# A block of gated delta-rule attention and a quantised FFN: last piece of an inverse, a transposing copy and the sums of key norms at other places of a hand-written slot table

## The chip, the cores and the metric

One Trainium2 chip, one core of it. The metric is the device time of one execution in microseconds (us), lower is better. The input is one sequence of 1024 tokens of width 256.

## The reference, cut to what matters

The hidden states are normalised, modulated (`h = layernorm(x) * (1 + ca) + sa`), and go through linear attention with a gated delta rule: 16 key heads, 32 value heads, 128 wide, in chunks of tokens. Of the chunk part the lines that the change touches are these:

```python
g = jnp.cumsum(g.reshape(B, H, N, chunk), axis=-1)
M = jnp.where(slow, jnp.einsum('bhnik,bhnjk->bhnij', k_beta, k) * decay, 0.0)
Ainv = jax.scipy.linalg.solve_triangular(eye + M, jnp.broadcast_to(eye, M.shape), lower=True)
v_t = Ainv @ v_beta
k_cum = Ainv @ (k_beta * jnp.exp(g)[..., None])
...
v_new = v_i - kc_i @ state
out_i = q_i * jnp.exp(g_i)[..., None] @ state + attn @ v_new
state = state * jnp.exp(g_last)[..., None, None] + jnp.einsum('bhck,bhcv->bhkv', k_dec, v_new)
```

The attention's output is normalised per head, gated with `silu(z)`, projected, multiplied by a gate `ga` of the modulation and added to `x`. Then a ternary-weight FFN follows with its own modulation (`sb`, `cb`, `gb`).

## The kernel before, in words

The kernel uses chunks of 128 tokens: 8 chunks. The 32 value heads are taken in 8 groups of 4 (with 2 key heads), so there are 64 steps of group and chunk, `SLOTS`. The program is written out in slots `s` from -10 to 64. "Slot 6" below means a slot with `s % 8 == 6`, and "slot 6 of group n" the one that prepares group n, that is `n = s // 8 + 2`. In slot `s` the engines do, interleaved by the table `SLOT`:

- C steps: the recurrence of chunk `s` (`ks`, `y`, `o`, `su`) and the output of chunk `s - 1` (`og`, `ot`, `yo`).
- J steps: what chunk `s + 1` needs that doesn't depend on the state: gate, mask and key products (`gate`, `mask`, `kq`; `nt` is the two products on VectorE), and the merges. The inverse of a 128x128 triangle is put together from four 32x32 inverses: `y4` and `x4` merge to 64, `y5` and `x5` to 128. `y4` (PE L512) reads `nt`; `x4` (PE L520, L522) reads `w4`, which VectorE copies from `y4` (L1017, L1018); ScalarE copies `x4`'s result into `xm` and `xt` (L744 to L746), and `y5` (PE L528) reads that. `z` (PE L504, ScalarE L740) is the output gate's projection, its silu on ScalarE.
- A steps: one projection tile (`p0`, `p1`), its convolution (three passes of VectorE, L953: `t0`, `t1`, `t2`), silu and transposes (`tr0`, `tr1`); and once in a group of 8 slots the steps that prepare group `n = s // 8 + 2`: `dk`, `dm`, `ln`, `ab`, `dg` in slot 1, `dexp`, `ntd` in slot 2, `qn` in slot 3, and the 32x32 inverses of all 8 chunks and 4 heads at once, row by row on VectorE (L1004, L1008), cut into 11 pieces by `INV_CUTS` and set into slots 2 to 6 by `INV_AT`.

`dm` (L966, L968) sums the squares of the keys from the diagonals; `ln` (L712, L714) makes logarithm and root of them on ScalarE, with a table load ahead of each. `ntd` (L987) makes the matrices that go by DMA through `nt_scratch` to `blk`, the inverse's input. After the last piece ScalarE makes the transposed copy `xtu` (L722, step `xt`), and SP stores `xu` and `xtu` and loads them as `xc` and `xtc`, from which POOL fills `xm` and `xt` (step `expand`, L813).

Every engine takes its instructions in the order of the table; semaphores order the engines among each other. There is no scheduler. Slots -10 to -1, the fill, have no recurrence: they prepare group 1. The lines on either side of the steps that move:

```python
SLOT = [..., "C.y", "J.mask", "J.kq", "C.ot", "C.o", "J.nt", "A.ntd", "A.dm", "A.t1", "C.su",
        "A.ln", "A.tr0", "A.xt", "J.y4", "J.z", "A.va", "J.x4", "A.ab", "C.yo", "A.vb", "J.y5", ...]
```

Of the kernel before, what the change touches and what calls it, by code (L numbers as in the profile page):

```python
# [16 lines left out]
C = 128  # L17
# [17 lines left out]
FILL = CT + 2  # L35
# [11 lines left out]
NCONST = EPS_L2 + 1  # L47

INV_CUTS = (0, 4, 7, 10, 12, 14, 16, 18, 21, 24, 27, 31)
INV_AT = {2: {"vc": 0}, 3: {"va": 1, "vb": 2, "vc": 3}, 4: {"va": 4, "vb": 5, "vc": 6}, 5: {"va": 7, "vb": 8, "vc": 9}, 6: {"va": 10}}  # L50
GROUP_AT = {1: ("dk", "dm", "ln", "ab", "dg"), 2: ("dexp", "ntd"), 3: ("qn",), 6: ("xt",)}

SLOT = ["J.expand", "C.ks", "J.gate", "A.dexp", "A.p0", "A.dk", "C.og", "A.t0", "C.y", "J.mask", "J.kq", "C.ot", "C.o", "J.nt", "A.ntd", "A.dm",
        "A.t1", "C.su", "A.ln", "A.tr0", "A.xt", "J.y4", "J.z", "A.va", "J.x4", "A.ab", "C.yo", "A.vb", "J.y5", "A.tr1", "A.t2", "A.qn",
        "A.p1", "J.x5", "A.silu", "A.dg", "A.vc", "C.rho", "C.fw"]


def steps(s):


    c = s % NC
    n = s // NC + 2
    for step in SLOT:
        kind, name = step.split(".")
        if kind == "C":
            x = s - 1 if name in ("og", "ot", "yo", "fw") else s
            if 0 <= x < SLOTS:
                yield name, x + NC
        elif kind == "J":
            if 0 <= s + 1 < SLOTS:  # L70
                yield name, s + 1 + NC
        elif name in ("p0", "p1", "t0", "t1", "t2", "silu", "tr0", "tr1"):
            x = s + FILL - (name[0] != "p") - (name[:2] == "tr")
            if 0 <= x < SLOTS:
                yield name, x + CT
        elif 1 <= n <= G:
            if name in INV_AT.get(c, ()):
                yield "inv", (n, INV_AT[c][name])
            elif name in GROUP_AT.get(c, ()):
                yield name, (n, 0)  # L80

# [17 lines left out]
def build(nc, x_in, wqkvT, wzT, wbT, waT, convT, dtb, alog, normw, woutT, w1T, w2T, w3T, c_in, wmod, consts, out):  # L99
    with ExitStack() as ctx:  # L100
# [255 lines left out]
        def _(pe):  # L356
# [21 lines left out]

            def modulation():
                pe.wait_ge(s_mod, 16)  # L380
                pe.wait_ge(s_pro["modc"], 1)
                mod_cols(range(6, 10))
                for i, n0 in enumerate((2 * D, 5 * D)):
                    for kt in range(KT):
                        m = pe.matmul(p0[:, i * D:(i + 1) * D], csil[:, kt:kt + 1].broadcast_to([P, P]),
                                      wmod_sb[:, kt, n0:n0 + D], start=(kt == 0), stop=(kt == KT - 1))
                m.then_inc(s_pro["mod"], 1)
# [70 lines left out]
            def diagonal_gates(n):  # L458
                par = n % 2
                pe.wait_ge(s_rows, 48 * n)  # L460
                pe.wait_ge(s_pro["modc0"], 2)
                pe.wait_ge(z_taken, max((n - 1) * NC + 3, NC))
                rb = rows[:, par, :].rearrange("p (h b i) -> p h b i", h=VG, b=NB)
                for hf, bk in enumerate((gb_ps, tr)):
                    if hf == 1:
                        pe.wait_ge(tr_done, 2 * (n * CT + 1) + 2)
                    for cl in range(4):
                        c = 4 * hf + cl
                        for b in range(NB):
# [118 lines left out]
            for s in slots():  # L588
                for name, i in steps(s):
                    if name in ("p0", "p1", "tr0", "tr1"):  # L590
                        tile_step(name, i)
                    elif name == "dk":
                        diagonal_keys(i[0])
                    elif name == "dg":
                        diagonal_gates(i[0])
                    elif name in ("gate", "mask", "kq", "z", "y4", "x4", "y5", "x5", "ks", "y", "o", "su", "ot", "yo"):
                        chunk_step(name, i)
                if s == -FILL:
                    gate_logits()
                if s == 1 - FILL:  # L600
                    gates()
                if s == 2 - FILL:
                    modulation()

            turn(1)
            n = 0
# [237 lines left out]
        def _(dve):  # L844
# [271 lines left out]
            for s in slots():  # L1116
# [13 lines left out]
                if s == 1 - FILL:  # L1130
                    decay()
                    gates()
                if s == 2 - FILL:
                    modulation()

            norm(1, 0)
# [11 lines left out]
            for n in range(2 * HT):  # L1148
# [19 lines left out]
                if t == HT - 1:  # L1168
                    for j in range(4):
                        c = hf * 4 + j  # L1170
# [45 lines left out]
```

## Time and profile before

| | |
|---|---|
| time, median of 3 | 1378.13 us (1377.22 to 1380.05) |
| profiled execution | 1379.65 us, span 1377.7 us |
| mean granted TensorE clock | 0.955 of 2.4 GHz |
| PE busy | 1191.9 us, 87% of the span |
| VectorE (DVE) busy | 977.4 us, 71% |
| ScalarE (ACT) busy | 930.5 us, 68% |
| GpSimd (POOL) busy | 380.7 us, 28% |

Slots have lengths of their own: slot 6 of group 6 takes 23.66 us and the slot before it 17.59 us. A slot is read here from one `gate` weight load on PE (L483) to the next. An engine with a high share is not by that what a slot waits for: each of the engines runs in order, and the wait that ends last is to be read in the timeline of that slot.

### The profile page before, as it was taken

Reading aid. Unit: us, or ns where it says so; the run is one execution under the profiler, and the core shown is the slowest. Engines: PE = TensorE matmul, PEld = TensorE weight load, DVE = VectorE, ACT = ScalarE, POOL = GpSimd, SP = SyncE. Lnnn points to the kernel's source line nnn. Section 1 sums busy time; section 2 is a strip of 40 time slices with the busy share of each in tenths; the row PEclk is TensorE's granted clock in tenths of the full one; section 3 lists DMA queues with packets and bytes.
Section 4 is the critical chain, followed back from the end, with each engine's and each line's share of the span. In section 5 each row is a group of like instructions: output and inputs, shape, how many; then the busy total and the mean of one; then the engine's idle time right before and its main releaser. Section 6 shows DMA issues by size and latency. Waiting matters only on the chain. (4 is left out here: it accounts for less than half of the span.)

```text
span 1377.7 us, 27253 instructions
## 1 busy us (share of the span) xinstructions
PE 1191.9 (87%) x9577; PEld 819.7 (59%) x9646; DVE 977.4 (71%) x2629; ACT 930.5 (68%) x2365; POOL 380.7 (28%) x281
## 2 busy tenths in 40 slices
PE   5857899899989998999989998999899998886587
PEld 4424566666656666666656665666666665665444
DVE  4685689567974799568956796579856894566476
ACT  4657777687767777777767777777678767453221
POOL 0002233233323133333322333323233332232100
PEclk9888999999999999999999999999999999998889
DMA  4014010401022100401040104010131004300000
GB/s 140 23 46 85 9 39 9 81 25 39 9 70 40 36 9 12 82 25 39 9 83 23 39 9 83 26 39 9 32 67 17 17 1 78 110 1 0 1 1 31
DMA packets 131110, 51.57 MB, mean 37 GB/s; under 512 B 103296, under 2 KB 123584, under 8 KB 130976
## 3 DMA queue, kind: packets, MB, share of 16 engines
q1 hardware_dynamic: 130976, 49.83, 15.9%
q8 instruction: 79, 1.29, 0.4%
q14 instruction: 55, 0.45, 0.1%
HBM read 35.99 MB, written 13.83 MB: 36 GB/s over the span
## 5 line engine op out<-in xcount | busy, mean ns | idle before, releaser
L824 POOL TENSOR_TENSOR rho<-msq,half 128x4 f32<-128x4 f32 x64 | 65.3, 1020 | 767.3 <-DVE msq L1052 767.3
L953 DVE SCALAR_TENSOR_TENSOR acc<-raw,cw,acc 128x1024 f32<-128x1024 f32 x192 | 246.8, 1285 | 6.3 <-ACT acc L674 4.1
L432 PE MATMUL l<-hT,wp 128*128 128x512 f32 x476 | 236.8, 622 | 15.9 <-ACT acc L674 6.0
L432 PEld LDWEIGHTS l<-hT,wp 128*128 128x128 f32 x476 | 89.4, 200 | 85.5 <-issue 77.3
L581 PE MATMUL p<-wo,ogT 128*128 128x256 f32 x512 | 129.0, 395 | 0.8 <-ACT ogT L764 0.8
L504 PE MATMUL gb_ps<-wz,hT 128*128 128x512 f32 x256 | 127.0, 618 | 0.0
L813 POOL TENSOR_TENSOR xt<-xtc,cst 128x512 f32<-128x512 f32 x64 | 125.7, 1964 | 0.0
L1065 DVE TENSOR_TENSOR yacc<-p,yacc 128x256 f32<-128x256 f32 x64 | 27.2, 425 | 117.9 <-PE p L581 117.1
L820 POOL TENSOR_TENSOR qe<-kq,qe 128x512 f32<-128x512 f32 x64 | 101.5, 1586 | 31.9 <-ACT qe L730 31.9
L673 ACT ACTIVATE raw<-l 128x512 f32<-128x512 f32 x119 | 70.7, 594 | 58.3 <-PE l L432 58.0
L1004 DVE TENSOR_TENSOR prod<-blk,xu 128x126 f32<-128x126 f32 (+35 forms) x488 | 100.1, 246 | 12.9 <-DMA blk<-nt_scratch 6.0
L692 ACT ACTIVATE v<-tr,kabs 128x128 f32<-128x128 f32 x244 | 69.7, 372 | 57.4 <-PE tr L443 57.4
L549 PE MATMUL p<-r,xt 128*128 128x128 f32 x448 | 67.8, 298 | 44.2 <-DVE r L1029 44.2
L813 POOL TENSOR_TENSOR xm<-xc,cst 128x512 f32<-128x512 f32 x64 | 81.3, 1271 | 87.4 <-DMA xc<-x_scratch 80.7
L549 PEld LDWEIGHTS p<-r,xt 128*128 128x128 f32 x448 | 59.9, 205 | 74.5 <-issue 74.2
L759 ACT ACTIVATE r<-o_ps 128x128 f32<-128x128 f32 x256 | 67.6, 284 | 53.2 <-PE o_ps L559 53.2
L581 PEld LDWEIGHTS p<-wo,ogT 128*128 128x128 f32 x512 | 93.1, 192 | 13.9 <-ACT ogT L764 1.0
L1008 DVE TENSOR_TENSOR xu<-xu,prod 128x126 f32<-128x126 f32 (+35 forms) x488 | 100.3, 247 | 0.5 <-DVE prod L1004 0.2
L559 PE MATMUL o_ps<-y,at 128*128 128x128 f32 x512 | 96.3, 278 | 0.4 <-ACT y L754 0.4
L1036 DVE TENSOR_TENSOR yd<-y,wdec 128x512 f32<-128x512 f32 x56 | 67.8, 1211 | 38.5 <-ACT y L754 38.3
L1029 DVE SCALAR_TENSOR_TENSOR r<-p,glob,v 128x128 f32<-128x128 f32 x224 | 63.1, 344 | 43.7 <-PE p L539 42.1
L558 PE MATMUL o_ps<-st,qe 128*128 128x128 f32 x448 | 88.9, 280 | 0.0
(227 smaller groups left out, 2605.0 us busy)
## 6 DMA issues: line engine op xcount, KB each, us to landing
wp<-wqkvT SPq DMA_DIRECT2D x64, 128.0 KB, 2.2
wz<-wzT SPq DMA_DIRECT2D x8, 512.0 KB, 4.7
nt_scratch<-xtu SPq DMA_DIRECT2D x8, 512.0 KB, 5.0
blk<-nt_scratch SPq DMA_DIRECT2D x8, 512.0 KB, 3.3
wo<-woutT SPq DMA_DIRECT2D x8, 512.0 KB, 3.5
x_scratch<-xu SPq DMA_DIRECT2D x8, 384.0 KB, 5.0
xt_scratch<-xtu SPq DMA_DIRECT2D x8, 384.0 KB, 5.4
xc<-x_scratch SPq DMA_DIRECT2D x8, 384.0 KB, 4.6
```

The lines of the kernel that those rows point to most:

```text
L432: m = pe.matmul(proj_bank(a, hf)[:, :], wp[:, kt, t, :], hT[:, kt, hf * 512:hf * 512 + 512], start=(kt == 0), stop=(kt == KT - 1))
L504: m = pe.matmul(gb_ps[:, :], hT[:, kt, tok(c)], wz[:, kt, :], start=(kt == 0), stop=(kt == KT - 1))
L549: m = pe.matmul(p0[:, h * C:(h + 1) * C], xt[:, ring, h, :], r[:, h, :] if c else v[:, par, c, h, :], start=True, stop=True)
L558: pe.matmul(o_ps[:, h * C:(h + 1) * C], qe[:, ring, h, :], st[:, c % 2, h, :], start=True, stop=False)
L559: m = pe.matmul(o_ps[:, h * C:(h + 1) * C], at[:, ring, h, :], y[:, h, :], start=(c == 0), stop=True)
L581: m = pe.matmul(p1[:, 0:D], ogT[:, h, :], wo[:, h, :], start=(h == 0), stop=(h == VG - 1))
L673: act.activation(raw[:, a % 2, 3 + hf * 512:3 + (hf + 1) * 512], src, ACT.Copy)
L813: pool.tensor_tensor(dst.rearrange("p h (a b) -> p h a b", a=NB), src[:, c * VG:(c + 1) * VG, :].unsqueeze(2).broadcast_to([P, VG, NB, B]) ...
L820: pool.tensor_tensor(pairs(qe[:, ring, :, :]), q4, pairs(qe[:, ring, :, :]), ALU.mult).then_inc(qe_ready, 1)
L953: dve.scalar_tensor_tensor(out=acc[:, a % 2, :], in0=raw[:, a % 2, k:k + S], scalar=cw[:, col, k:k + 1], in1=acc[:, a % 2, :], op0=ALU.mul ...
L1004: dve.tensor_tensor(p3s[i], blk[:, j, a:b].unsqueeze(2).broadcast_to([P, b - a, j + 1]), xu[:, j, 0:j + 1].unsqueeze(1).broadcast_to([P, b ...
L1008: dve.tensor_tensor(xu[:, a:b, 0:j + 1], xu[:, a:b, 0:j + 1], p3s[i], ALU.subtract).then_inc(inv_step, 1)
```

## The change

Three groups of steps are moved in the table. The last piece of the inverse (piece 10) goes from `va`, behind `y4`, to a new step `v0`, ahead of `nt`. `ntd` goes ahead of `nt` too. `xt` (the copy `xtu`), `dm` and `ln` go from ahead of `y4` to behind it: `dm` just behind `y4`, `xt` and `ln` behind `z` and ahead of `x4`. In the fill the modulation's second half goes from slot -8 to the ends of slots -5 (PE) and -4 (VectorE), with waits that keep the banks free for it, and the first group's inverse (`INV_FIRST`) starts in slot -5 with three pieces where it started in slot -6 with one.

```diff
@@ -47,11 +47,12 @@
 NCONST = EPS_L2 + 1
 
 INV_CUTS = (0, 4, 7, 10, 12, 14, 16, 18, 21, 24, 27, 31)
-INV_AT = {2: {"vc": 0}, 3: {"va": 1, "vb": 2, "vc": 3}, 4: {"va": 4, "vb": 5, "vc": 6}, 5: {"va": 7, "vb": 8, "vc": 9}, 6: {"va": 10}}
+INV_AT = {2: {"vc": 0}, 3: {"va": 1, "vb": 2, "vc": 3}, 4: {"va": 4, "vb": 5, "vc": 6}, 5: {"va": 7, "vb": 8, "vc": 9}, 6: {"v0": 10}}
+INV_FIRST = {3: {"va": 0, "vb": 1, "vc": 2}, 4: {"va": 3, "vb": 4, "vc": 5}, 5: {"va": 6, "vb": 7, "vc": 8}, 6: {"v0": 9, "va": 10}}
 GROUP_AT = {1: ("dk", "dm", "ln", "ab", "dg"), 2: ("dexp", "ntd"), 3: ("qn",), 6: ("xt",)}
 
-SLOT = ["J.expand", "C.ks", "J.gate", "A.dexp", "A.p0", "A.dk", "C.og", "A.t0", "C.y", "J.mask", "J.kq", "C.ot", "C.o", "J.nt", "A.ntd", "A.dm",
-        "A.t1", "C.su", "A.ln", "A.tr0", "A.xt", "J.y4", "J.z", "A.va", "J.x4", "A.ab", "C.yo", "A.vb", "J.y5", "A.tr1", "A.t2", "A.qn",
+SLOT = ["J.expand", "C.ks", "J.gate", "A.dexp", "A.p0", "A.dk", "C.og", "A.t0", "C.y", "A.v0", "A.ntd", "J.mask", "J.kq", "C.ot", "C.o", "J.nt",
+        "A.t1", "C.su", "A.tr0", "J.y4", "A.dm", "J.z", "A.va", "A.xt", "A.ln", "J.x4", "A.ab", "C.yo", "A.vb", "J.y5", "A.tr1", "A.t2", "A.qn",
         "A.p1", "J.x5", "A.silu", "A.dg", "A.vc", "C.rho", "C.fw"]
 
 
@@ -74,8 +75,9 @@
             if 0 <= x < SLOTS:
                 yield name, x + CT
         elif 1 <= n <= G:
-            if name in INV_AT.get(c, ()):
-                yield "inv", (n, INV_AT[c][name])
+            pieces = (INV_FIRST if n == 1 else INV_AT).get(c, {})
+            if name in pieces:
+                yield "inv", (n, pieces[name])
             elif name in GROUP_AT.get(c, ()):
                 yield name, (n, 0)
 
@@ -378,6 +380,7 @@
 
             def modulation():
                 pe.wait_ge(s_mod, 16)
+                pe.wait_ge(dtmp_ready, 2)
                 pe.wait_ge(s_pro["modc"], 1)
                 mod_cols(range(6, 10))
                 for i, n0 in enumerate((2 * D, 5 * D)):
@@ -458,7 +461,8 @@
             def diagonal_gates(n):
                 par = n % 2
                 pe.wait_ge(s_rows, 48 * n)
-                pe.wait_ge(s_pro["modc0"], 2)
+                if n > 1:
+                    pe.wait_ge(s_pro["modc0"], 2)
                 pe.wait_ge(z_taken, max((n - 1) * NC + 3, NC))
                 rb = rows[:, par, :].rearrange("p (h b i) -> p h b i", h=VG, b=NB)
                 for hf, bk in enumerate((gb_ps, tr)):
@@ -476,6 +480,7 @@
                 g, c = divmod(u, NC)
                 par, ring = g % 2, u % 2
                 if name == "gate":
+                    pe.wait_ge(s_pro["modc0"], 2)
                     pe.wait_ge(s_rows, 48 * g)
                     pe.wait_ge(z_taken, u)
                     if c == 3 and g < G:
@@ -599,7 +604,7 @@
                     gate_logits()
                 if s == 1 - FILL:
                     gates()
-                if s == 2 - FILL:
+                if s == -5:
                     modulation()
 
             turn(1)
@@ -1130,7 +1135,7 @@
                 if s == 1 - FILL:
                     decay()
                     gates()
-                if s == 2 - FILL:
+                if s == -4:
                     modulation()
 
             norm(1, 0)
```

The names in the rows below are those of the text above; line numbers of the changed kernel are 5 higher on VectorE and ScalarE. First VectorE in slot 6 of group 6 (`w` is `w4`, `acc` a convolution, `st` the state), before, from `yd` (the C step `y`) to `w4`:

```order
L1036 TENSOR_TENSOR yd<-y,wdec 128x512
L1083 TENSOR_TENSOR nt<-kq_ps,at 128x512
L1085 TENSOR_TENSOR at<-kq_ps,at 128x512
L953 SCALAR_TENSOR_TENSOR acc<-raw,cw,acc 128x1024
L1045 SCALAR_TENSOR_TENSOR st<-st,glob,p 128x128 x4
L1017 TENSOR_SCALAR w<-l 32x4x32
L1018 TENSOR_SCALAR w<-l 32x4x32
L1004 TENSOR_TENSOR prod<-blk,xu 128x56 x2
L1008 TENSOR_TENSOR xu<-xu,prod 128x2x28 x2
L1004 TENSOR_TENSOR prod<-blk,xu 128x58
L1004 TENSOR_TENSOR prod<-blk,xu 128x29
L1008 TENSOR_TENSOR xu<-xu,prod 128x2x29
```

and after the change, from the same `yd`:

```order
L1041 TENSOR_TENSOR yd<-y,wdec 128x512
L1009 TENSOR_TENSOR prod<-blk,xu 128x56 x2
L1013 TENSOR_TENSOR xu<-xu,prod 128x2x28 x2
L1009 TENSOR_TENSOR prod<-blk,xu 128x58
L1009 TENSOR_TENSOR prod<-blk,xu 128x29
L1013 TENSOR_TENSOR xu<-xu,prod 128x2x29
L1013 TENSOR_TENSOR xu<-xu,prod 128x29
L1009 TENSOR_TENSOR prod<-blk,xu 128x30 x2
L1013 TENSOR_TENSOR xu<-xu,prod 128x30 x2
L1009 TENSOR_TENSOR prod<-blk,xu 128x31
L1013 TENSOR_TENSOR xu<-xu,prod 128x31
L1088 TENSOR_TENSOR nt<-kq_ps,at 128x512
```

The 14 instructions of piece 10 stood behind `nt`, `at`, a convolution, `st` and `w4`; now they stand between `yd` and `nt`.

Next ScalarE in slot 1 of a group, before, from the squares (step `o`) to the copies of `x4`:

```order
L759 ACTIVATE r,osum<-o_ps 128x128 x4
L712 ACT_TABLE_LOAD
L712 ACTIVATE lnk<-kraw,cst 128x16
L714 ACT_TABLE_LOAD
L714 ACTIVATE kabs<-lnk 128x16
L700 ACTIVATE ktok<-tr 128x4x128
L740 ACT_TABLE_LOAD
L740 ACTIVATE zt<-gb_ps 128x512
L744 ACTIVATE xm<-l 32x4x32
L745 ACTIVATE xt<-l 32x4x32
L746 ACTIVATE xt<-l 32x4x32
```

and after:

```order
L764 ACTIVATE r,osum<-o_ps 128x128 x4
L705 ACTIVATE ktok<-tr 128x4x128
L745 ACT_TABLE_LOAD
L745 ACTIVATE zt<-gb_ps 128x512
L717 ACT_TABLE_LOAD
L717 ACTIVATE lnk<-kraw,cst 128x16
L719 ACT_TABLE_LOAD
L719 ACTIVATE kabs<-lnk 128x16
L749 ACTIVATE xm<-l 32x4x32
L750 ACTIVATE xt<-l 32x4x32
L751 ACTIVATE xt<-l 32x4x32
```

The logarithm and root with their two table loads stood ahead of the copy of `tr0` and the silu of `z`; now they stand behind them, and the three copies of `x4` behind both. Further on in the same slot of ScalarE, from the copy of `x5` to the exponentials of slot 2, after the change:

```order
L754 ACTIVATE xt<-l 64x4x64
L690 ACT_TABLE_LOAD
L690 ACTIVATE kq<-acc 128x1024
L735 ACT_TABLE_LOAD
L735 ACTIVATE qe<-gb_ps 128x512
L722 ACTIVATE xtu<-xtu 128x1024
```

where before there stood one table load less:

```order
L749 ACTIVATE xt<-l 64x4x64
L685 ACTIVATE kq<-acc 128x1024
L730 ACT_TABLE_LOAD
L730 ACTIVATE qe<-gb_ps 128x512
L717 ACTIVATE xtu<-xtu 128x1024
```

The table load ahead of the silu (now L690) is new: the table in place is the exponential's. There are 7 of these, one for each of groups 2 to 8.

## Rows read from the trace of the kernel before

**Rows 1.** The page, part 1: busy us, share of the span, instructions.
```profile
PE 1191.9 (87%) x9577; PEld 819.7 (59%) x9646; DVE 977.4 (71%) x2629; ACT 930.5 (68%) x2365; POOL 380.7 (28%) x281
```

**Rows 2.** Waits of PE, in total, times, longest (us).
```profile
PE l L528 <- ACT xt L746: 33.8, 16, 4.2
```

**Rows 3.** Slot 6 windows: us; busy PE, PEld, DVE, ACT, POOL; clock; DMA, GB/s.
```profile
1125.88:1147.83 21.95, 15.75 (x119) 12.26 (x119) 14.61 (x50) 14.38 (x33) 7.11 (x5) 0.87 0.24 54
sum 166.93, PE 129.98 PEld 89.31 DVE 104.70 ACT 107.46 POOL 63.43; mean PE 18.57 PEld 12.76 DVE 14.96 ACT 15.35 POOL 9.06
```

**Rows 4.** Windows: a slot 5, a slot 1, the fill during the inverse.
```profile
813.27:830.86 17.59, 16.92 (x126) 11.69 (x126) 17.27 (x56) 13.76 (x37) 6.18 (x4) 1.00 0.05 13
739.42:760.69 21.27, 19.41 (x289) 13.55 (x289) 13.56 (x29) 16.80 (x35) 4.14 (x5) 1.00 0.05 14
76.38:110.35 33.97, 19.15 (x51) 9.83 (x50) 33.79 (x135) 16.02 (x40) 0.00 (x0) 0.80 0.04 12
```

**Rows 5.** Timeline, slot 5 of group 6: start us, duration us, instruction.
```profile
821.93 1.98 PE L504 MATMUL gb_ps<-wz,hT 128*128 128x512 f32 x4
...
824.12 0.60 ACT L740 ACTIVATE zt<-gb_ps 128x512 f32<-128x512 f32 x1
...
826.34 0.68 PE L528 MATMUL l<-xm,nt 128*64 128x64 f32 x8
```

**Rows 6.** Timeline, slot 6 of group 6, with idle time and its releaser in brackets.
```profile
835.99 1.77 DVE L1036 TENSOR_TENSOR yd<-y,wdec 128x512 f32<-128x512 f32 x1
...
837.17 1.72 POOL L820 TENSOR_TENSOR qe<-kq,qe 128x512 f32<-128x512 f32 x1
...
837.68 0.68 DVE L1083 TENSOR_TENSOR nt<-kq_ps,at 128x512 f32<-128x512 f32 x1
...
839.60 0.45 PE L512 MATMUL l<-xm,nt 128*32 128x32 f32 x16
...
841.97 0.34 DVE L1004 TENSOR_TENSOR prod<-blk,xu 128x56 f32<-128x56 f32 x2
...
842.08 0.19 PE L520 MATMUL l<-w,xt 128*32 128x32 f32 x1
...
843.88 1.96 ACT L722 ACTIVATE xtu<-xu 128x1024 f32<-128x1024 f32 x1 [3.04 <-DVE xu L1008]
...
848.65 1.07 PE L528 MATMUL l<-xm,nt 128*64 128x64 f32 x8 [4.19 <-ACT xt L746]
```

**Rows 7.** Timeline, ScalarE and TensorE in slot 1 of group 6.
```profile
748.87 1.28 ACT L712 ACT_TABLE_LOAD   x1
...
751.90 0.58 ACT L700 ACTIVATE ktok<-tr 128x512 f32<-128x512 f32 x1
...
752.16 0.19 PE L520 MATMUL l<-w,xt 128*32 128x32 f32 x1 [0.90 <-DVE w L1018]
...
754.42 0.27 ACT L744 ACTIVATE xm<-l 32x128 f32<-32x128 f32 x1
...
755.29 0.68 PE L528 MATMUL l<-xm,nt 128*64 128x64 f32 x8 [0.76 <-ACT xt L746]
```

**Rows 8.** Timeline, slot 2 of group 6.
```profile
764.61 0.61 ACT L754 ACTIVATE y<-p 128x512 f32<-128x512 f32 x1
...
765.36 0.46 PE L558 MATMUL o_ps<-st,qe 128*128 128x128 f32 x2
...
777.34 0.26 DVE L1004 TENSOR_TENSOR prod<-blk,xu 128x16 f32<-128x16 f32 x2 [0.69 <-issue]
```

**Rows 9.** Timeline of VectorE in the fill.
```profile
51.62 0.69 DVE L931 COPY gab<-p 128x512 f32<-128x512 f32 x1 [5.11 <-PE p L385]
...
54.01 0.69 DVE L943 SCALAR_TENSOR_TENSOR gab<-r,yd 128x512 f32<-128x512 f32 x1
...
67.76 2.60 DVE L953 SCALAR_TENSOR_TENSOR acc<-raw,cw,acc 128x1024 f32<-128x1024 f32 x2
76.38 0.26 DVE L1004 TENSOR_TENSOR prod<-blk,xu 128x16 f32<-128x16 f32 x2 [6.02 <-DMA blk<-nt_scratch]
```

## The prediction

> **What bounds the kernel now.** The page first: PE is busy for 87% of the span [rows 1], so a change pays only where PE stands idle or runs at the lower clock. Then the waits of PE: the second longest pair in its list is `y5` on the copies of `x4` by ScalarE, 33.8 us in 16 waits, the longest 4.2 [rows 2]. Then windows from one `gate` load to the next. A slot 5 takes 17.59 us, with PE busy for 16.92 [rows 4]; the seven slots 6 take 166.93 us, 21.95 the last, so that the first six average (166.93 - 21.95) / 6 = 24.16 us, 6.6 more than slot 5. The granted clock is 0.87 in the last and 1.00 in slot 5, which means stretches at 1.2 GHz in place of 2.4 [rows 3, 4].
>
> The timeline of slot 6 tells why. VectorE gets to piece 10 of the inverse at 841.97; ScalarE idles for 3.04 us until it ends at 843.88, copies `xtu` for 1.96, then loads a table, makes the silu of `z`, and only then copies `x4`. `y5` starts at 848.65 after 4.19 us of idle PE, and its matmuls take 1.07 us in place of 0.68, since the clock has fallen [rows 5, 6]. Slot 1 takes 21.27 us with clock 1.00; its idle stretches are 0.90 ahead of `x4` and 0.76 ahead of `y5` [rows 4, 7].
>
> **Slot 6 after.** I replay group 6. `yd` takes 1.77 us, to 837.76. POOL's instruction of 1.72 us starts at 837.17, and `yd` is not done before; `nt` at 837.68 runs through POOL's in its usual 0.68 [rows 6]. I read this as: VectorE with two operands in SBUF and POOL take turns, and `nt`, which reads PSUM, is exempt. Piece 10 is of the first kind, and no row shows one beside POOL's work; I take it as blocked until POOL is done at 837.17 + 1.72 = 838.89. It then needs 843.88 - 841.97 = 1.91 us, so `nt` starts at 840.8, 3.1 later than before. The string from `nt` to `x4` on PE is 842.08 - 837.68 = 4.40 us long, all VectorE [rows 6]. So:
>
> - `y4`: `nt` done at 841.5, start 841.6 where it was 839.60. PE idles 2.0.
> - `x4`: 840.8 + 4.4 = 845.2.
> - ScalarE: `z` starts on PE 0.4 after `y4`, at 842.0; the silu follows 824.12 - 821.93 = 2.19 later [rows 5], ends at 844.8; the copy `xtu` takes 1.96, to 846.8; from the first copy of `x4` to `y5` it is 755.29 - 754.42 = 0.87 [rows 7]. `y5` at 847.7.
> - PE allows `y5` a little earlier: in slot 5 `z` ends at 821.93 + 1.98 = 823.91, `x4` follows at once and `y5` is at 826.34, 2.4 later; so 845.2 + 2.4 = 847.6.
>
> `y5` comes 0.95 us earlier, and the idle time lies in two pieces, 2.0 and about 1.1, that the 4.19 are not. I therefore let the clock stay up. From `y5` to the slot's end a slot 5 takes 830.86 - 826.34 = 4.52 us [rows 4, 5]. The new slot is 847.7 - 830.86 + 4.52 = 21.4 us against 24.16: 2.8 less, in six slots 16.8. The last, without the projection's work at its end, had 21.95; I take 1.6. Sum 18.4 us less.
>
> The Trainium skill, "SBUF — State Buffer", section "Who interferes with whom", says that a VectorE instruction with two SBUF inputs contends with a GpSimd instruction that reads SBUF, and that the one that comes second blocks fully; the rows on `yd` and `nt` agree, and it would make piece 10 wait as I assume. That is the rule that speaks against this place for the piece: without it `nt` would start 1.1 us earlier.
>
> **Slots 1 and 2 after.** Moving `dm` behind `y4` takes two instructions of VectorE out of the string to `x4`, and the 0.90 of idle PE ahead of `x4` goes. It doesn't help, since `y5` waits for ScalarE. There the silu ends at z's start + 2.19 + 0.60: `z` starts at 749.28 (0.37 behind `y4`), so 752.1. Now `ln` follows: from its first table load to the next instruction 751.90 - 748.87 = 3.03 us [rows 7]. The copies of `x4` start at 755.1 in place of 754.42, `y5` at 756.0 in place of 755.29: 0.7 later. PE idles some 2.2 us there.
>
> Then `ln` leaves the exponential's table, and the silu of slot 1 needs a load that it did not need: 1.28 us [rows 7]. From there ScalarE has no idle time (the row of `y` has no bracket, nor has any row before it back to the silu of slot 1): `y` ends at 764.61 + 0.61 = 765.22, and PE starts `o`, which needs it, at 765.36, without slack [rows 8]. So 0.7 + 1.28, some 2.0 us of delay, reach PE; the string from `y` to `x4` in slot 2 holds `yd`, `nt`, `at`, `ntd` and the rest in both orders, and gives nothing back. `ntd` done earlier starts the DMA to `blk` earlier: VectorE idles 0.69 us ahead of piece 0 at 777.34 [rows 8], so the gain lies between nothing and 0.7; most of it falls where PE doesn't wait, and I take 0.2. Net 1.8 a group, in seven 12.4 us more.
>
> The Trainium skill, "ScalarE: Activation LUTs", section "What ACT_TABLE_LOAD costs", puts a drain of 1.38 us beside the load of 1.28. No drain shows between the load and the activation in this trace: the load at 748.87 and all of `ln` fit into 3.03 us. With it the sum would be 7 * 1.38 = 9.7 us worse.
>
> **The fill.** VectorE waited 5.11 us for the modulation at 51.62, then worked on it for 54.01 + 0.69 - 51.62 = 3.1 us, and waited 6.02 us for `blk` at 76.38; from there to the end of the inverse it is busy for 33.79 of 33.97 us [rows 4, 9]. After: two convolution passes (2.60 us [rows 9]) go into the wait for `blk`, -2.6; the chain to `blk` is some 0.5 shorter, since the modulation is gone from it; and 3.1 of modulation fall into the busy stretch. Sum 0: -2.6 - 0.5 + 3.1. PE's part of the modulation hides in its idle time, 19.15 of 33.97 us busy [rows 4]. Bounds: -3 (all 3.1 hidden) to +2.
>
> **Sum.** -18.4 + 12.4 + 0 = -6.0 us; on the profiled execution's 1379.65 this gives 1373.65. The runs' median is 1.5 below that execution, so 1378.13 - 6.0 = 1372.1 us, 0.44% faster. A change under 0.2% (2.8 us) can't be told from none here.
>
> **Rivals.**
>
> *More gain.* Piece 10 isn't blocked by POOL, or the delay in slots 1 and 2 is smaller than 1.8. Unblocked, `y5` in slot 6 comes at 846.6, 1.1 earlier, in seven groups 7.7: 1364.4. For it: no row shows an inverse instruction beside POOL's. Against: `yd` is of the same kind. If only `y5`'s 0.7 counted in slot 1 and the table load hid, the gain would grow by 9 as well: 1363. Chance 0.2.
>
> *Slower: the clock falls nevertheless.* PE idles 2.0, 1.1 and 0.2 us within 8 us of slot 6, and if that is enough for a fall in each of the six slots, the price is what it is now: the stretch behind `y5` averages 24.16 - 17.78 = 6.38 us against 4.52, where 17.78 is `y5`'s place in the slot (848.65 - 830.86): 1.86 a slot, 11.2 in all, 1383.3, 0.38% slower. It decides from five falls on ((6.0 + 2.8) / 1.86 = 4.7), in slots 6 or, with the new 2.2 us of idle, in slots 1. For it: even in the last slot 6 the clock is at 0.87 on average [rows 3]. Against: slot 1 has 1.66 us of idle in two pieces at clock 1.00 [rows 4, 7]. Chance 0.15.
>
> *No change.* Slots 1 and 2 cost about a microsecond more a group, or the gain in slot 6 stays at the 0.95 of `y5` in some groups: 1375.5 to 1381. Chance 0.2. The drain of the Trainium skill ("ScalarE: Activation LUTs", above) would by itself give 1372.1 + 9.7 = 1381.8; I give it 0.02 of this chance, as `ln`'s 3.03 us leave no room for it.
>
> My forecast has 0.45.
>
> **From this the numbers.** Likeliest 1372.1; its own range, 1368 to 1375. The range of 8 in 10 takes in the more-gain case down to 1362 and the clock case to 1383. Faster by over 0.2% (under 1375.4): 0.45 + 0.2 and little of the rest, 0.66. Within: 0.16. Slower: 0.18.
>
> **What the profile after would show.** Right: slot 6 windows of 21 to 21.7 us with clock 1.00; piece 10's first instruction stretched or started near the end of POOL's; PE's wait for `x4`'s copies in slot 6 gone, new waits of `y4` on `nt` (2 us) and `x4` on `w4` (1); slot 1 windows up by 0.7, slot 2 windows up by 1.2, 7 table loads more; `y5` in slot 1 waiting 2.2 us; the first `gate` at 109.7 as before. Wrong: clock under 0.95 in slots 6, slots 1 and 2 unchanged, or a first `gate` moved by more than 2 us.

## The result and the profile after

| | before | after |
|---|---|---|
| time, median | 1378.47 us (1376.92 to 1380.05, 6 runs) | 1370.88 us (1367.37 to 1373.97, 6 runs) |
| ratio | | 0.995, 95% interval 0.9932 to 0.9968 |
| profiled execution | 1379.65 us, span 1377.7 | 1373.97 us, span 1372.1 |
| granted clock, mean | 0.955 | 0.964 |
| seven slots 6 | 166.93 us | 143.01 us |
| seven slots 1 | 149.85 us | 159.80 us |
| seven slots 2 | 124.4 us | 131.15 us |

The kernel is 0.5% faster, 1370.9 us against the 1372.1 predicted. The sum holds two misses that nearly cancel: slots 6 gave 23.9 us in place of 18.4, and slots 1 and 2 took 16.7 in place of 12.4. That the total comes so close is in part luck. The two profiled executions differ by 5.7 us and the medians by 7.6, as the profile of the changed kernel is of the slowest of its six runs. Lines of the changed kernel are 5 higher than those of before on VectorE, ScalarE and POOL and on most of PE: `y4` is L517, `x4` L525, `y5` L533, `o` L563.

The busy times on the page after, as in [rows 1]:

```profile
PE 1193.7 (87%) x9646; PEld 816.9 (60%) x9646; DVE 988.0 (72%) x2629; ACT 941.5 (69%) x2372; POOL 374.8 (27%) x281
```

and the waits of PE, as in [rows 2] (in total, times, longest, in us):

```profile
PE l L533 <- ACT xt L751: 18.5, 9, 2.4
PE l L525 <- DVE w L1023: 15.2, 27, 1.2
PE l L517 <- DVE nt L1088: 11.2, 7, 1.7
PE o_ps L563 <- ACT y L759: 7.1, 7, 1.0
```

The wait of `y5` on the copies of `x4` fell from 33.8 us in 16 waits to 18.5 in 9, and its longest from 4.2 to 2.4. Two kinds of waits are new, `y4` on `nt` and `o` on `y`. That of `x4` on `w4` has moved: before it was 16.4 us in 22 waits, among them some 1.2 us in most slots 1; now there is none in the slots 1 and one of 1.22 in each slot 6.

Windows of slot 6 after, group 6, the last one and the sum of the seven, as in [rows 3] (us; busy PE, PEld, DVE, ACT, POOL; clock; DMA share, GB/s):

```profile
828.43:849.11 20.68, 16.99 (x128) 11.73 (x127) 15.97 (x50) 15.38 (x36) 7.88 (x6) 1.00 0.20 39
...
1122.42:1141.36 18.94, 15.22 (x120) 11.61 (x119) 15.99 (x50) 13.28 (x32) 6.16 (x4) 0.91 0.13 25
sum 143.01, PE 117.14 PEld 81.93 DVE 111.89 ACT 105.55 POOL 53.34; mean PE 16.73 PEld 11.70 DVE 15.98 ACT 15.08 POOL 7.62
```

All of the first six take 20.68 us, the clock at 1.00. Their PE is busy for 16.99 us, 0.07 more than in a slot 5 [rows 4]; the rest above 17.6 is idle time. This slot starts with its `gate` at 828.39. Here is slot 6 of group 6 in the timeline (start us, duration us, instruction; in brackets the idle time ahead and its releaser), beside [rows 6]:

```profile
833.52 1.76 DVE L1041 TENSOR_TENSOR yd<-y,wdec 128x512 f32<-128x512 f32 x1
...
834.70 1.72 POOL L825 TENSOR_TENSOR qe<-kq,qe 128x512 f32<-128x512 f32 x1
...
835.21 1.41 DVE L1009 TENSOR_TENSOR prod<-blk,xu 128x56 f32<-128x56 f32 x2
...
836.53 0.33 DVE L1013 TENSOR_TENSOR xu<-xu,prod 128x56 f32<-128x56 f32 x2
...
837.96 0.19 DVE L1013 TENSOR_TENSOR xu<-xu,prod 128x31 f32<-128x31 f32 x1
838.07 0.69 DVE L1088 TENSOR_TENSOR nt<-kq_ps,at 128x512 f32<-128x512 f32 x1
...
838.91 0.45 PE L517 MATMUL l<-xm,nt 128*32 128x32 f32 x16 [1.71 <-DVE nt L1088]
...
841.30 0.60 ACT L745 ACTIVATE zt<-gb_ps 128x512 f32<-128x512 f32 x1 [1.62 <-PE gb_ps L509]
...
841.80 1.96 ACT L727 ACTIVATE xtu<-xu 128x1024 f32<-128x1024 f32 x1
...
842.49 0.19 PE L525 MATMUL l<-w,xt 128*32 128x32 f32 x1 [1.22 <-DVE w L1023]
...
843.78 0.27 ACT L749 ACTIVATE xm<-l 32x128 f32<-32x128 f32 x1
...
844.79 0.68 PE L533 MATMUL l<-xm,nt 128*64 128x64 f32 x8
```

The first product of piece 10 (two instructions) takes 1.41 us until POOL's instruction ends at 834.70 + 1.72 = 836.42; the one behind it needs 0.33. `nt` follows at 838.07, and PE idles 1.71 ahead of `y4` and 1.22 ahead of `x4`. ScalarE does the silu of `z`, then `xtu` for 1.96, then the copies of `x4`, and `y5` follows at 844.79 without an idle row. The clock stays up: `y5` takes 0.68 us where it took 1.07.

Slot 1 after, groups 3 and 8, as windows (columns as above):

```profile
290.94:314.15 23.21, 20.83 (x290) 14.53 (x289) 13.66 (x29) 16.76 (x35) 4.13 (x5) 0.93 0.04 12
...
1029.17:1050.87 21.70, 19.32 (x290) 13.51 (x289) 13.65 (x29) 16.81 (x35) 4.12 (x5) 1.00 0.01 2
sum 159.80, PE 141.74 PEld 97.97 DVE 95.57 ACT 117.34 POOL 28.91; mean PE 20.25 PEld 14.00 DVE 13.65 ACT 16.76 POOL 4.13
```

and what stands ahead of `y5` on ScalarE and PE in group 6, beside [rows 7], with `y5` of group 3 as the first row and that of group 8 as the last:

```profile
307.15 1.06 PE L533 MATMUL l<-xm,nt 128*64 128x64 f32 x8 [2.38 <-ACT xt L751]
...
747.31 0.60 ACT L745 ACTIVATE zt<-gb_ps 128x512 f32<-128x512 f32 x1 [0.39 <-PE gb_ps L509]
...
747.92 1.28 ACT L717 ACT_TABLE_LOAD   x1
749.22 0.31 ACT L717 ACTIVATE lnk<-kraw,cst 128x16 f32<-128x16 f32 x1
749.54 1.28 ACT L719 ACT_TABLE_LOAD   x1
...
751.96 0.68 PE L533 MATMUL l<-xm,nt 128*64 128x64 f32 x8 [2.38 <-ACT xt L751]
...
1045.47 0.68 PE L533 MATMUL l<-xm,nt 128*64 128x64 f32 x8 [2.38 <-ACT xt L751]
```

In each of the seven slots 1 `y5` waits for 2.38 us, as the table loads and `ln` now stand ahead of the copies of `x4`. In group 8 (and in 2) the slot takes 21.70 and 21.60 us, 0.7 more than the usual 20.94. Group 2 had 22.34 before, with a wait of 1.2 us early in the slot that is gone, so its slot got shorter. In groups 3, 4, 5 and 7 the clock falls behind the wait of `y5`, to 0.93 in the window: those slots take 23.2 to 24.7 (in group 4's 24.67 there is also an early wait of 1.2 us that the slot had before, as 1.3). In groups 3 and 7 `y5` itself already takes 1.06 and 1.02 us; in 4 and 5 it takes 0.68, and the fall comes behind it.

Slot 2 of group 6 after, beside [rows 8]:

```profile
756.43 1.28 ACT L690 ACT_TABLE_LOAD   x1
...
762.70 0.61 ACT L759 ACTIVATE y<-p 128x512 f32<-128x512 f32 x1
...
763.45 0.46 PE L563 MATMUL o_ps<-st,qe 128*128 128x128 f32 x2 [1.01 <-ACT y L759]
...
763.97 1.21 DVE L992 TENSOR_TENSOR xtu<-blk,xtu 128x1024 f32<-128x1024 f32 x1
```

The new table load at 756.43 delays `y`, and PE waits 1.01 us for it where it waited for nothing. A slot 2 takes 18.73 us, 17.77 before.

### The profile page after: what moved, and what is told of

Its sections match the earlier page's. It is cut to its first block, busy times and chain, and to the rows that moved or that the text cites. A ratio compares the mean times of both kernels' runs of the same rounds, so it can differ in the third digit from the quotient of the medians.

```text
span 1372.1 us, 27336 instructions
## 1 busy us (share of the span) xinstructions
PE 1193.7 (87%) x9646; PEld 816.9 (60%) x9646; DVE 988.0 (72%) x2629; ACT 941.5 (69%) x2372; POOL 374.8 (27%) x281
## 4 chain that ended last, share of the span: by engine, by line
PE 49%; DVE 26%; ACT 11%; issue 9%; DMA 1%; ACTq 0%; DVEq 0%; POOL 0%
PE p L586 8%; PE l L435 7%; PE gb_ps L509 5%; DVE prod L1009 4%; DVE acc L958 4%; DVE xu L1013 4%; PE p L554 3%; PE o_ps L563 3%; PE tr L446 3%; PE kq_ps L503 3%; PE o_ps L564 3%; DVE r L1034 2%; PE l L533 2%; PE p L571 2%; ACT L735 2%
## 5 line engine op out<-in xcount | busy, mean ns | idle before, releaser
L958 DVE SCALAR_TENSOR_TENSOR acc<-raw,cw,acc 128x1024 f32<-128x1024 f32 x192 | 251.8, 1312 | 7.1 <-ACT acc L679 4.8
L818 POOL TENSOR_TENSOR xt<-xtc,cst 128x512 f32<-128x512 f32 x64 | 120.9, 1888 | 0.0
L1009 DVE TENSOR_TENSOR prod<-blk,xu 128x126 f32<-128x126 f32 (+35 forms) x488 | 107.4, 261 | 3.8 <-DMA blk<-nt_scratch 2.7
L825 POOL TENSOR_TENSOR qe<-kq,qe 128x512 f32<-128x512 f32 x64 | 100.6, 1572 | 21.8 <-ACT qe L735 21.8
L764 ACT ACTIVATE r<-o_ps 128x128 f32<-128x128 f32 x256 | 67.8, 285 | 52.7 <-PE o_ps L564 52.7
L563 PE MATMUL o_ps<-st,qe 128*128 128x128 f32 x448 | 89.8, 283 | 7.1 <-ACT y L759 7.1
```

Of the source, the lines that this page charges most:

```text
L563: pe.matmul(o_ps[:, h * C:(h + 1) * C], qe[:, ring, h, :], st[:, c % 2, h, :], start=True, stop=False)
L818: pool.tensor_tensor(dst.rearrange("p h (a b) -> p h a b", a=NB), src[:, c * VG:(c + 1) * VG, :].unsqueeze(2).broadcast_to([P, VG, NB, B]) ...
L825: pool.tensor_tensor(pairs(qe[:, ring, :, :]), q4, pairs(qe[:, ring, :, :]), ALU.mult).then_inc(qe_ready, 1)
L958: dve.scalar_tensor_tensor(out=acc[:, a % 2, :], in0=raw[:, a % 2, k:k + S], scalar=cw[:, col, k:k + 1], in1=acc[:, a % 2, :], op0=ALU.mul ...
L1009: dve.tensor_tensor(p3s[i], blk[:, j, a:b].unsqueeze(2).broadcast_to([P, b - a, j + 1]), xu[:, j, 0:j + 1].unsqueeze(1).broadcast_to([P, b ...
```

## The experiments

All times are medians, the ratios against the kernel before, run beside each on the same chip; medians of different experiments can be of different chips. "Slots 1", "2" and "6" are the seven slots of each kind, read from `gate` to `gate`. The diffs show the part of the table that changes.

**1. `dm` and `ln` back in their place, all else as in the change.**

```diff
-..., "J.nt", "A.t1", "C.su", "A.tr0", "J.y4", "A.dm", "J.z", "A.va", "A.xt", "A.ln", "J.x4", ...
+..., "J.nt", "A.dm", "A.t1", "C.su", "A.ln", "A.tr0", "J.y4", "J.z", "A.va", "A.xt", "J.x4", ...
```

> Undoes one part of the change: dm and ln go back to their old places (dm behind nt, ln ahead of tr0), all the rest is as changed. Theory: the two moves of dm and ln cost the changed kernel 0.7 us of ScalarE ahead of y5, 1.3 us of a new table load, and in some groups a fall of the clock in slot 1; slots 1 took 159.8 us in the changed profile against 149.9 before, slots 2 131.1 against 124.4. Undone, the time is 15 to 17 us under the changed kernel, about 1355. By the sizes of the prediction (12.4 us) it would be 1358.5. Rival: ln behind z is what makes slot 6 or the fill shorter, or the string to x4 gains from dm; then it is at or above 1371.

Measured: 1359.36 us, 0.9877 (0.9858 to 0.9895). Slots 6 stay at 20.67 us; five of the slots 1 are back at 20.95 to 21.6 us and the seven take 150.4 us, 9.4 less than after; slots 2 take 18.58 to 18.59. So the new places of `dm` and `ln` together (no run moves one of them alone) cost the changed kernel some 10 us (0.995 against 0.9877), nearly all of it in slot 1. That is less than the 15 to 17 expected: slots 2 keep 18.6 us where 17.8 was hoped for, which experiment 8 explains.

**2. `dm` and `ln` moved alone, in the kernel before.**

```diff
-..., "J.nt", "A.ntd", "A.dm", "A.t1", "C.su", "A.ln", "A.tr0", "A.xt", "J.y4", "J.z", "A.va", "J.x4", ...
+..., "J.nt", "A.ntd", "A.t1", "C.su", "A.tr0", "A.xt", "J.y4", "A.dm", "J.z", "A.va", "A.ln", "J.x4", ...
```

> The kernel before with only dm behind y4 and ln behind z. Theory: slower by 12.4 (the prediction's sizes, without falls of the clock) to 17 us (as the two profiles' slots 1 and 2 differ), 1391 to 1395.5; slot 1 with a wait of y5 of about 2.3 us, slot 2 with one of o on y of 1 us. Rival: dm and ln gain by themselves (0.9 us of wait ahead of x4 in seven slots 1 gone): 1372.

Measured: 1400.32 us, 1.0177 (1.0156 to 1.0198). Slots 1 take 162.2 us, 12.4 more than before, slots 2 133.9, 9.5 more, slots 6 168.5, 1.6 more: 23.5 in sum. The total stands above what was expected, as in five of the seven slots 1 the clock falls to 0.93 and they take 23.2 to 24.7 us; the other two take 21.60 and 22.97, the latter with the early wait of 1.2 us. Of the 12.4 us some 4.6 are the wait itself (7 * 0.66, from 21.60 against 20.94), and the other 7.8 are the five falls, at 1.6 each.

**3. Piece 10 just behind `nt`, `dm` and `ln` as in 1.**

```diff
-..., "C.y", "A.v0", "A.ntd", "J.mask", "J.kq", "C.ot", "C.o", "J.nt", "A.dm", ...
+..., "C.y", "A.ntd", "J.mask", "J.kq", "C.ot", "C.o", "J.nt", "A.v0", "A.dm", ...
```

> As the run before the last but with piece 10 directly behind the two products, ahead of dm and the convolution: y4 no longer waits for it, POOL's multiplication of qe has ended by then. Theory of the port: the first product of the inverse, 1.41 us for two in the changed profile, goes back to 0.34, y4's wait of 1.7 us goes, x4 waits about 1.9 us, slot 6 takes 19.7 us against 20.7: 7 us under e1_ln_back, about 1348. Rival (no port effect, only VectorE's string counts): x4 is as late as before, slot 6 as long as in e1_ln_back, no difference.

Measured: 1356.33 us, 0.9859 (0.9838 to 0.9881). Its slot 6 of group 6:

```profile
823.44 1.72 POOL L825 TENSOR_TENSOR qe<-kq,qe 128x512 f32<-128x512 f32 x1
...
823.95 0.68 DVE L1088 TENSOR_TENSOR nt<-kq_ps,at 128x512 f32<-128x512 f32 x1
...
825.27 0.33 DVE L1009 TENSOR_TENSOR prod<-blk,xu 128x56 f32<-128x56 f32 x2
...
825.88 0.45 PE L517 MATMUL l<-xm,nt 128*32 128x32 f32 x16
...
828.93 1.96 ACT L727 ACTIVATE xtu<-xu 128x1024 f32<-128x1024 f32 x1
...
830.14 0.19 PE L525 MATMUL l<-w,xt 128*32 128x32 f32 x1 [1.90 <-DVE w L1023]
```

Behind POOL's instruction (its end is 825.16) the first product takes 0.33 us where it took 1.41 beside it: the block is shown. `y4` waits for nothing. But the piece is now between `nt` and `w4`, and `x4` waits for 1.90 us; in two of the six slots the clock falls behind it, and these take 21.20 us in place of 19.58. So the total is 3 us under experiment 1, which the intervals don't separate, and stays above the 1348 us expected.

**4 and 5. Slot 6's moves alone: piece 10 at `v0` and `xt` behind `z`; then piece 10 alone.**

```diff
-INV_AT = {..., 6: {"va": 10}}
+INV_AT = {..., 6: {"v0": 10}}
-..., "C.y", "J.mask", ..., "A.tr0", "A.xt", "J.y4", "J.z", "A.va", "J.x4", ...
+..., "C.y", "A.v0", "J.mask", ..., "A.tr0", "J.y4", "J.z", "A.va", "A.xt", "J.x4", ...
```

The second kernel has the same lines with `A.xt` left where it was.

> The kernel before with only piece 10 at v0 and the copy xtu behind z. Theory: this is where all of the gain is: slots 6 take 143 us in place of 166.9, so 1378.5 - 24 = 1354.5, the same as e1_ln_back within 2 us, since ntd and the moves in the fill give nothing. By the prediction's size (18.4) 1360. Rival: ntd and the fill give several us; then it is above e1_ln_back by that.

> The kernel before with only piece 10 moved ahead of the products; the copy xtu stays ahead of the silu of z on ScalarE. Theory: VectorE's string (y4 and x4 late by 1.7 and 1.2 us) sets slot 6, and ScalarE, done with the copy at 12 us of the slot and with the silu at 13.9, is not late: y5 at 16.4, slot 6 at 20.7, 1354. Rival: both moves are needed, and slot 6 stays near 23: 1372.

Measured: 1355.02 us, 0.9848 (0.9829 to 0.9866), with `xt` moved, and 1355.05 us, 0.984 (0.981 to 0.9869), without. In both the slots 6 take 20.67 us and 18.95 at the end, the same as in the changed kernel, and slots 1 and 2 are those of before. So piece 10's place gives all that the change gains in slot 6. The edit also moves piece 10 of the first group, in the fill: from the first instruction of the inverse to the second `gate` it is 50.1 and 50.3 us there, against 52.4 before, so some 2 us of these two totals come from the fill. The changed kernel has piece 9 at `v0` there and piece 10 at `va`, and 53.2; no run joins the two. With the piece ahead of `nt`, `xtu` is off the path wherever it stands: in slot 6 of group 6 of the second kernel ScalarE starts it at 824.29 and the copies of `x4` end at 829.84, but PE gets to `y5` only at 830.82, with no idle time ahead of it. What is left is `y4` on `nt`, 1.7 us, and `x4` on `w4`, 1.2.

**6. `xt` behind `z` alone, piece 10 in its old place.**

```diff
-..., "A.ln", "A.tr0", "A.xt", "J.y4", "J.z", "A.va", "J.x4", ...
+..., "A.ln", "A.tr0", "J.y4", "J.z", "A.va", "A.xt", "J.x4", ...
```

> The kernel before with only the copy xtu moved behind the silu of z; piece 10 stays behind w4. Theory: the copy's order on ScalarE is what cost slot 6 its time. The inverse ends at 13.0 us of the slot as before, the copy at 15.0, the copies of x4 at 15.8, y5 at 15.9 where the changed kernel has 16.4 and the kernel before 17.8; slot 6 takes 20.2 to 20.7 us if the clock stays up, so 1376.5 - 24 = 1352 to 1355, all of the gain without moving the piece. Rival: PE's idle time ahead of y5 (2.3 us) lets the clock fall in some slots 6, 1 to 2 us each: 1356 to 1364. Rival that the piece's place matters as much: above 1365.

Measured: 1356.69 us, 0.9855 (0.983 to 0.9879). The silu no longer waits for `xtu`, but the copies of `x4` do:

```profile
829.51 1.96 ACT L722 ACTIVATE xtu<-xu 128x1024 f32<-128x1024 f32 x1 [1.12 <-DVE xu L1008]
...
831.49 0.27 ACT L744 ACTIVATE xm<-l 32x128 f32<-32x128 f32 x1
...
832.37 0.68 PE L528 MATMUL l<-xm,nt 128*64 128x64 f32 x8 [2.28 <-ACT xt L746]
```

`y5` waits for 2.28 us here. Two of the six slots 6 take 20.14 us, and in the other four the clock falls and they take 21.8.

**7. `xt` behind the copies of `x4`, piece 10 in its old place.**

```diff
-..., "A.tr0", "A.xt", "J.y4", "J.z", "A.va", "J.x4", "A.ab", ...
+..., "A.tr0", "J.y4", "J.z", "A.va", "J.x4", "A.xt", "A.ab", ...
```

> The kernel before with only the copy xtu moved further, behind the copies of x4; piece 10 at its old place behind w4. Theory: neither VectorE's string to x4 nor ScalarE's to y5 then holds any of the inverse, slot 6 takes about 18.1 us like its neighbours, 5.9 us under the kernel before in six slots and 3.5 in the last: 1376.5 - 39 = 1337. Rival: what is behind it (the copy of tr1, the p1 copies, the stores and loads of xc and xtc by SP, POOL's expansions in slot 7) is then late by 1 to 2 us: 1345.

Measured: **1335.52 us**, 0.9698 (0.967 to 0.9726). Slot 6 of group 6 as a window:

```profile
806.13:823.90 17.77, 16.89 (x127) 11.69 (x126) 15.00 (x50) 15.47 (x36) 7.18 (x5) 1.00 0.12 24
```

and, with the start and duration first,

```profile
818.05 0.27 ACT L744 ACTIVATE xm<-l 32x128 f32<-32x128 f32 x1
...
818.91 0.19 DVE L1008 TENSOR_TENSOR xu<-xu,prod 128x31 f32<-128x31 f32 x1
819.14 2.00 ACT L722 ACTIVATE xtu<-xu 128x1024 f32<-128x1024 f32 x1 [0.27 <-DVE xu L1008]
819.64 0.68 PE L528 MATMUL l<-xm,nt 128*64 128x64 f32 x8
```

The copies of `x4` are done before piece 10 ends, `xtu` starts behind them, and `y5` waits for nothing. The six slots take 17.79 us, as long as a slot 5 within 0.2, so the stall of before is gone whole: with one step moved, the seven slots 6 take 124.2 us where they took 166.93.

**8. `ntd` ahead of `nt` alone.**

```diff
-..., "C.y", "J.mask", "J.kq", "C.ot", "C.o", "J.nt", "A.ntd", "A.dm", ...
+..., "C.y", "A.ntd", "J.mask", "J.kq", "C.ot", "C.o", "J.nt", "A.dm", ...
```

> The kernel before with only ntd moved ahead of the products. Theory of the port: ntd, with two operands in SBUF, stands right behind yd and waits for POOL's multiplication of qe, the products that read PSUM no longer hide that time; y4 waits about 0.4 and x4 1.2 us, slots 2 take 18.6 us in place of 17.8: 6 us slower, 1382. Rival, the prediction's step: the string from y to x4 is the same sum in both orders, and blk comes earlier: 1375 to 1376.5.

Measured: 1384.95 us, 1.0057 (1.0037 to 1.0077). Slots 2 take 18.58 us in place of 17.77, which is 5.7 in seven; the ratio puts the total at 5 to 11 us. Its slot 2 of group 6:

```profile
766.44 1.72 POOL L820 TENSOR_TENSOR qe<-kq,qe 128x512 f32<-128x512 f32 x1
...
766.95 2.29 DVE L987 TENSOR_TENSOR xtu<-blk,xtu 128x1024 f32<-128x1024 f32 x1
...
769.16 0.68 DVE L1083 TENSOR_TENSOR nt<-kq_ps,at 128x512 f32<-128x512 f32 x1
...
769.99 0.45 PE L512 MATMUL l<-xm,nt 128*32 128x32 f32 x16 [0.43 <-DVE nt L1083]
```

`ntd`, with both operands in SBUF, starts while POOL works on `qe` and takes 2.29 us where it takes 1.21 in the changed kernel; there `y` is late, and POOL's instruction starts at 762.24 and is over when `ntd` starts at 763.97. `nt` and `y4` come behind it.

**9. Experiment 7 with `dm` behind `y4` and `ln` behind `x4`.**

```diff
-..., "A.ntd", "A.dm", "A.t1", "C.su", "A.ln", "A.tr0", "J.y4", "J.z", "A.va", "J.x4", "A.xt", "A.ab", ...
+..., "A.ntd", "A.t1", "C.su", "A.tr0", "J.y4", "A.dm", "J.z", "A.va", "J.x4", "A.xt", "A.ln", "A.ab", ...
```

> The best edit so far (transposing copy behind x4) with the squared distances behind y4 and the norm sums behind x4. Theory: what the norm sums cost in their place of the changed kernel is two things, the wait at y5 in slot 1 (2.38 us against 0.90) and one more table load ahead of the gate's work; behind x4 the first is gone and x4 in slot 1 loses its wait (0.76 us), so slots 1 are 19.5 to 20.2 us (20.94 before), while the table load now lies between the norm sums and the gate's silu and reaches y in slot 2: 18.8 to 19.2 us (17.77 before). Sum over seven groups: about -6 and +8, so 1334 to 1341 us, against 1335.5 of the same kernel without them. Rival: the norm sums come so late that the silu and y wait for them fully, slots 2 reach 20 us or more: 1345 us. Second rival: the table load is hidden as before: 1329 us.

("Squared distances" in it is the step `dm`.) Measured: 1334.28 us, 0.9682 (0.9659 to 0.9704). Slots 1 take 19.15 to 19.73 us, one 20.80, 13.0 less in sum than in experiment 7; slots 2 take 19.19, 10.0 more. That takes `ln`'s two costs apart: behind the copies of `x4` it holds up nothing in slot 1, so the 2.38 us ahead of `y5`, and the falls of the clock, come from standing ahead of them; the table load ahead of the next silu costs 1.4 us in each slot 2, here as in experiment 2. The expectation had the same two parts with smaller sizes, -6 and +8 us. A slot 1 is even 1.8 us shorter than before (19.15 against 20.94): the waits of `x4` (1.22) and `y5` (0.43) that it had are both gone. The waits of PE show the second cost alone, with the count of seven slots:

```profile
PE o_ps L558 <- ACT y L754: 7.1, 7, 1.0
```

and VectorE in slot 2 of group 6 shows what the late `y` does to `nt`:

```profile
736.26 0.69 DVE L1083 TENSOR_TENSOR nt<-kq_ps,at 128x512 f32<-128x512 f32 x1 [0.38 <-ACT at L735]
```

ScalarE makes `at` behind `y`, so `nt` waits for it behind `yd`. In the changed kernel `ntd` stands in that gap.

**10. The fill's moves alone.** The order of the loop is that of before; `modulation`, its waits and `INV_FIRST` are the change's.

```diff
+INV_FIRST = {3: {"va": 0, "vb": 1, "vc": 2}, ..., 6: {"v0": 9, "va": 10}}
-                if s == 2 - FILL:
+                if s == -5:
                     modulation()
-                if s == 2 - FILL:
+                if s == -4:
                     modulation()
```

> The kernel before with the changed kernel's fill alone (modulation and first pieces moved, the order of the loop as before). Theory: the moves in the fill give time, which in the changed kernel the norm sums' place took back: the gate of the second step comes at 125.4 us of the span against 128.8, and the total is 3.4 us less, 1373 us. Rival, the prediction's own sum for the fill: no gain, second gate at 128.8, 1376.5 us.

Measured: 1376.69 us, 0.9982 (0.9967 to 0.9996), which is 2.5 us less, 0.6 to 4.5. The second gate came at 128.12 us, not at 125.4: the theory that the norm sums' place eats the fill's gain falls. The gates of single profiles scatter with the start, and so I read the fill from the product of `xu` on VectorE (L889 of before, L894 of after), which comes at 26.3 to 29.9 us, whatever the kernel. In the changed kernel it is this row, and the inverse starts here:

```profile
29.54 0.43 DVE L894 TENSOR_TENSOR xu<-xu,ktok 128x256 f32<-128x256 f32 x1 [13.60 <-ACT xu L662]
...
75.54 0.26 DVE L1009 TENSOR_TENSOR prod<-blk,xu 128x16 f32<-128x16 f32 x2 [2.72 <-DMA blk<-nt_scratch]
```

From `xu` to the start of the inverse it is 46.00 us here. Over the six profiles with the fill of before (that kernel's, and experiments 2 and 6 to 9) it is 45.9 to 49.7, mean 47.7; over the six with the new fill (the changed kernel's, and 1, 3 and 10 to 12) 45.0 to 46.0, mean 45.5. From there to the second gate it is 52.4 to 52.7 and 53.1. On average the chain to `blk` gained 2.2 us, though two of the six with the old fill lie at 45.9 and 46.1, beside the new ones, and the part behind it lost 0.6.

**11 and 12. Experiments 7 and 9, each with the fill's moves.** The lines are those of 7 and 10, and of 9 and 10.

> The two gains together: the transposing copy behind x4 and the fill's moves, the norm sums where they were. Theory: the gains add, 1335.5 less 3.4: about 1332 us, slots 6 at 17.8 us. Rival: the fill's moves give nothing, 1335.5 us.

> The changed kernel's moves with other places: transposing copy and norm sums behind x4, the squared distances behind y4, the last piece and the matrices for the inverse where they were before, and the changed kernel's fill. Theory: the parts add. Slots 6 at 17.8 us, slots 1 and 2 at 19.2 us each as in the same kernel without the fill's moves, and from the first product of the inverse's input on VectorE (start of xu) to the gate of the second step about 98.2 us against 99.7: 1332 to 1334 us, 0.966 to 0.968 of the kernel before. Rival: the fill's moves lose their 2 us to the other changes, 1334 to 1336 us.

Measured: 1335.37 us, 0.9694 (0.9673 to 0.9716), and 1332.96 us, 0.9683 (0.9664 to 0.9703). Experiments 7, 9, 11 and 12 can't be told apart by these intervals: that the fill adds its 2 us to them isn't shown. Each of the four is 2.5% to 2.8% faster than the changed kernel, by the medians.

## Why the prediction came out, point by point

- **What bounds slot 6.** The wait of `y5` on ScalarE went, and `y4` and `x4` wait for VectorE in its place. `y4` came at 10.52 us of the slot for 10.75 predicted, `x4` at 14.10 for 14.34, `y5` at 16.40 for 16.84.
- **The sum of slot 6** is the term that was too small: 18.4 us predicted, 23.9 measured. A new slot takes 20.68 us, not 21.4, since `nt` starts 0.26 us sooner in the slot, `y5` comes 0.44 sooner, and the rest of the slot takes 4.28 us and not 4.52; the last slot 6 lost 3.0 us and not 1.6.
- **POOL blocks piece 10.** Shown: 1.41 us beside POOL's instruction, 0.33 behind it (experiment 3). The Trainium skill, "SBUF — State Buffer", section "Who interferes with whom", has the rule that a VectorE instruction with two SBUF inputs contends with a GpSimd instruction that reads SBUF, and the trace agrees, for piece 10 and for `ntd` (2.29 us against 1.21). The prediction counted both the block, 1.1 us, and the piece's own 1.91. The block measured 1.08 (1.41 - 0.33), and from POOL's end to `nt` it was 1.65 (838.07 - 836.42), so the mechanism held. What it did not ask is whether the piece had to stand on the way to `x4` at all: freed of the block in experiment 3 the slot still takes 19.58 us, while with the piece behind `w4` and `xtu` behind the copies of `x4` it takes 17.79. Its reading of `yd` was off in one thing. What held `yd` up in slot 6 was POOL's instruction ahead of `qe` (L813, at 834.92 for 2.28 us), which ended at 837.20; `yd` was done 0.56 us later, and it takes 0.68 where POOL isn't in its way. `qe` in turn takes 1.72 beside `yd` and 1.26 in slot 2 of the changed kernel, where `yd` comes late.
- **Slots 1.** The 0.7 us a slot is what the two quiet ones show (21.60 and 21.70 against 20.94). The step "PE idles some 2.2 us there" was right in size (2.38), but its consequence stood only in the rival: in four of seven slots 1 the clock fell behind it, at about 1.6 us each (23.21 - 21.60), 6.4 us. With the 4.9 predicted that is 11.3; group 2's early wait, which this profile no longer has, takes 1.4 off, and slots 1 cost 9.95 us. The forecast let the clock stay up in both places; in the first six slots 6 it did.
- **Slots 2.** 6.7 us for 7.6 predicted. The step "the string from `y` to `x4` holds `yd`, `nt`, `at`, `ntd` in both orders, and gives nothing back" missed a cost: with `y` on time, `ntd` ahead of `nt` meets POOL's `qe` and costs 5.7 us (experiment 8). In the changed kernel `y` is a microsecond late, and `ntd` comes behind POOL's instruction. So the two costs don't add: `ntd`'s place alone takes 0.8 us a slot, the table load alone 1.4 (experiments 2 and 9), and both together 0.96. The load alone costs more than the 1.08 a slot that the prediction had, and with it in place `ntd` ahead of `nt` gives 0.46 us back, as it fills the time in which `nt` waits for `at` (0.38 in experiment 9). That the term came within 0.9 us is luck: two errors of opposite sign.
- **The table load.** 1.28 us, as predicted: `lnk` starts at 749.22, 0.02 us behind the end of the load of 747.92. The Trainium skill, "ScalarE: Activation LUTs", section "What ACT_TABLE_LOAD costs", puts a drain of 1.38 us beside the load; no row here shows one, and the 1.4 us that experiment 9 finds in a slot 2 leave no room for it.
- **The fill.** Sum 0 predicted, 2.5 us gained (experiment 10). The step that missed is "the chain to `blk` is some 0.5 shorter": it was 2.2 in the profiles. The other two, 2.6 less and 3.1 more behind it, hold in their sum within 0.1 (53.13 against 52.57 on average, so 0.56 more); no row takes them apart. The first gate did not stay at 109.7 as stated, but came at 106.6, which the prediction had named as a sign against it; the second came at 128.7, against 128.8.
- **The rivals.** "The clock falls nevertheless" came half true: in slots 1, not in slots 6, and four times where five were needed to turn the sum. "More gain" held in slot 6, but for other reasons than an unblocked piece.

Left open: why a wait of the same 2.38 us is followed by the lower clock in four of the slots 1 and not in three (in experiment 2 in five and not in two). Among slots 6, the runs show it more often behind longer waits: none of the first six with waits of 1.7 and 1.2 us (changed kernel, experiments 1, 4 and 5), two of six with 1.9, four of six with 2.28, and all six with 4.19 in the kernel before. Each is the count of one profile.

## What to carry to other kernels

When an engine in order does a long copy that nobody needs soon, first ask what stands behind it on that engine, and put the copy behind that: `xt` moved from ahead of `y4` to behind `x4` gave 41 us, where making its input ready earlier gave 21 and new waits. Before a step goes ahead of another on VectorE, look at what POOL does at that moment, and at what the step pushes back. And where the clock is up, an idle stretch of 2 us has two prices, itself and a fall that comes only sometimes; count the places that have one.

## What was not expected of the hardware

The fall of the clock is uneven for one and the same wait (above), and it makes kernels differ by 1.6 us a time: in experiment 2, with all else equal, the falls brought the loss in slots 1 from 0.7 us a slot to 1.8 on average. Two delays on one path need not add, as `y` late by 1 us took `ntd` out of POOL's way. And the start of the kernel scatters by 3.6 us between profiles (26.3 to 29.9 at `xu`), more than the fill's moves give; a gate's time read alone would have told a wrong story, and did so once here.
